# A Fourier tower on one core: rows of T by way of DRAM, five V slots, convolution two units ahead

## The diff under test

The rows of T are stored to a new DRAM tensor td, ordered by ky (with a constant matrix rows_t whose columns are in that order), and loaded into T in ten loads of two ky each; TensorE waits for each pair's load. The weights of the next layer are loaded at the start of the pixel phase instead of before its fourth group. VS has five slots instead of four. The three convolution matmuls of a unit are a stage of their own (conv), two units ahead of its z; the first unit's split and conv come ahead of the spectral phase in layers 1 to 3. SyncE's loop over groups is now one over units.

```diff
@@ tower_stages
     for layer in range(LAYERS):
         last = layer == LAYERS - 1
+        if layer > 0:
+            yield layer, "split", 0, 0
+            yield layer, "conv", 0, 0
         for i in range(PAIRS + 2):
...
-        yield layer, "split", 0, 0
+        if layer == 0:
+            yield layer, "split", 0, 0
+            yield layer, "conv", 0, 0
+        yield layer, "split", 0, 1
+        yield layer, "conv", 0, 1
         for n in range(UNITS * GROUPS):
             u, g = n // GROUPS, n % GROUPS
-            if n + 1 < UNITS * GROUPS:
-                yield layer, "split", (n + 1) // GROUPS, (n + 1) % GROUPS
+            if n + 2 < UNITS * GROUPS:
+                yield layer, "split", (n + 2) // GROUPS, (n + 2) % GROUPS
             yield layer, "z", u, g
...
+            if n + 2 < UNITS * GROUPS:
+                yield layer, "conv", (n + 2) // GROUPS, (n + 2) % GROUPS
...
-V_SLOTS = 4
+V_SLOTS = 5
...
+            "rows_t": rows.transpose(0, 1, 4, 2, 3).reshape(128, 80).astype(f),
...
+    td = nc.dram_tensor("td", (MODES, UNITS, 4, 4, 512), F32, kind="Internal").ap()
...
@@ sync
             for layer in range(LAYERS):
 
+                if layer > 0:
+                    for r in range(4):
+                        sp.wait_ge(u_out[r], (q * FORWARD + layer) * (16 * UNITS))
+                    for i in range(PAIRS):
+                        src = td[2 * i:2 * i + 2].rearrange("k u a r n -> (u a r) k n")
+                        sp.dma_start(T[:, 2 * i:2 * i + 2, :], src).then_inc(t_in[i], 16)
                 for i in range(PAIRS):
...
-                for u in range(UNITS + 2):
-                    if 2 <= u + 1 < UNITS:
-
-                        sp.wait_ge(z_filled, q * Z_USES + Z_AT[(layer, "z", u - 1, 3)] + 1)
-                        sp.dma_start(UT[:, (u + 1) % 2, :, :], vd[:, u + 1]).then_inc(v_in[(u + 1) % 2], 16)
-                    if u == 3 and layer + 1 < LAYERS:
-                        sp.wait_ge(mix_emptied, q * MIX_USES + 2 + MIX_AT[(layer, "mix", PAIRS - 1, 0)] + 1)
-                        load_weights(layer + 1)
+                if layer + 1 < LAYERS:
+                    sp.wait_ge(mix_emptied, q * MIX_USES + 2 + MIX_AT[(layer, "mix", PAIRS - 1, 0)] + 1)
+                    load_weights(layer + 1)
+                for n in range(8, GROUPS * UNITS + 5):
+                    if n % 4 == 0 and n < GROUPS * UNITS:
+
+                        u = n // 4
+                        sp.wait_ge(z_filled, q * Z_USES + Z_AT[(layer, "z", u - 2, 3)] + 1)
+                        sp.dma_start(UT[:, u % 2, :, :], vd[:, u]).then_inc(v_in[u % 2], 16)
                     if layer == LAYERS - 1:
                         continue
-                    for n in range(4 * u - 5, 4 * u - 1):
-                        if not 0 <= n < 4 * UNITS:
-                            continue
-                        v, r = n // 4, n % 4
+                    for v, r in [((n - 5) // 4, (n - 5) % 4)] if n > 8 else [(0, 0), (0, 1), (0, 2), (0, 3)]:
                         sp.wait_ge(rows_emptied, q * ROWS_USES + 2 + ROWS_AT[(layer, "rows", v, r)] + 1)
-                        sp.dma_start(T[16 * v + r:16 * v + 16:4, :, :], U[:, r, :]).then_inc(u_out[r], 16)
+                        sp.dma_start(td[:, v, :, r, :], U[:, r, :]).then_inc(u_out[r], 16)
@@ tensor
                 elif kind == "spec":
-                    if a == 0:
-
-                        for r in range(4):
-                            pe.wait_ge(u_out[r], (q * FORWARD + layer) * (16 * UNITS))
+                    pe.wait_ge(t_in[a], (q * FORWARD + layer) * 16)
...
+                elif kind == "conv":
+                    at = Z_AT[(layer, "z", a, b)]
+                    pe.wait_ge(z_emptied, q * Z_USES + at + 1)
+                    pe.wait_ge(x_split, q * Z_USES + at + 1)
+                    for k, (data, weight) in enumerate(PRODUCTS):
...
+                        mm = pe.matmul(z_banks[at % 2][:, :], lhs, rhs, start=(k == 0), stop=False)
+                    mm.then_inc(convolved, 1)
...
-                    pe.matmul(r_banks[ROWS_AT[stage] % 2][0:80, :], rows_c[:, 0:80], XT[:, a % 2, b, :], start=True, stop=True) \
+                    pe.matmul(r_banks[ROWS_AT[stage] % 2][0:80, :], rows_t[:, :], XT[:, a % 2, b, :], start=True, stop=True) \
@@ vector, split
-                    dve.wait_ge(z_emptied, q * Z_USES + Z_AT[key] + 1)
                     if layer == 0:
+
                         dve.wait_ge(planes_in, (q + 1) * (16 * GROUPS))
+                    if Z_AT[key] >= 2:
+
+                        dve.wait_ge(convolved, q * Z_USES + Z_AT[key] - 1)
```

More of the change, by code:

```diff
@@ L163, in tower @@
     rows_c, spec_c = sb("rows_c", [128, WIDE]), sb("spec_c", [128, 2, 2, WIDE])
-    spec_t, cols_t, pix_t = sb("spec_t", [128, 64]), sb("cols_t", [128, 128]), sb("pix_t", [80, 128])
+    rows_t, spec_t, cols_t, pix_t = sb("rows_t", [128, 80]), sb("spec_t", [128, 64]), sb("cols_t", [128, 128]), sb("pix_t", [80, 128])
     ident = sb("ident", [128, 128])
@@ L185, in tower @@
     p_filled, p_emptied = sem("p_filled"), sem("p_emptied")
-    z_filled, z_emptied = sem("z_filled"), sem("z_emptied")
+    z_filled, z_emptied, convolved = sem("z_filled"), sem("z_emptied"), sem("convolved")
     h_filled, h_emptied = sem("h_filled"), sem("h_emptied")
@@ L193, in tower @@
     first_out = [sem(f"first_out{k}") for k in range(V_SLOTS)]
+    t_in = [sem(f"t_in{i}") for i in range(PAIRS)]
     u_out = [sem(f"u_out{r}") for r in range(4)]
@@ L198, in tower @@
     const_loads = [(rows_c[:, :], d["rows"]), (spec_c[:, :, :, :], d["spec"].rearrange("p (a b n) -> p a b n", a=2, b=2)),
-                   (spec_t[:, :], d["spec_t"]), (cols_t[:, :], d["cols_t"]), (pix_t[:, :], d["pix_t"]),
+                   (rows_t[:, :], d["rows_t"]), (spec_t[:, :], d["spec_t"]), (cols_t[:, :], d["cols_t"]), (pix_t[:, :], d["pix_t"]),
                    (conv_w, d["conv_w"].rearrange("p l n -> p (l n)")), (conv_b[:, :], d["conv_b"]),
@@ L374, in _ @@
                         pe.matmul(h_banks[kyh][:, :], cols_t[rows, :], GT[rows, a % 2, :], start=True, stop=True).then_inc(h_filled, 1)
+                elif kind == "conv":
[3 more added lines that the diff above has]
+                    for k, (data, weight) in enumerate(PRODUCTS):
+                        lhs, rhs = conv_r[:, weight, 128 * layer:128 * layer + 128], XS[:, at % 2, data, :]
+                        if layer == 0:
+                            lhs, rhs = conv0_w[:, weight, :], rhs[0:16]
+                        mm = pe.matmul(z_banks[at % 2][:, :], lhs, rhs, start=(k == 0), stop=False)
+                    mm.then_inc(convolved, 1)
                 elif kind == "z":
@@ L381, in _ @@
                         pe.wait_ge(v_in[a % 2], ((q * LAYERS + layer) * per_layer + (a + 1) // 2) * 16)
[L382 to L390, removed]
+                    zb = z_banks[Z_AT[stage] % 2]
                     for r in range(4):
```

## The program it belongs to

```python
def _spectral_conv(x, w):                       # M1 = M2 = 20
    x_ft = jnp.fft.rfft2(x, norm='ortho')
    out = jnp.einsum('bixy,ioxy->boxy', x_ft[:, :, :M1, :M2], w.astype(x_ft.dtype))
    out_ft = jnp.zeros((B, w.shape[1], H, W // 2 + 1), dtype=x_ft.dtype)
    out_ft = out_ft.at[:, :, :M1, :M2].set(out)
    return jnp.fft.irfft2(out_ft, s=(H, W), norm='ortho')
x = coords @ fc0_w + fc0_b
for sw, cw, cb in ((sw0, cw0, cb0), (sw1, cw1, cb1), (sw2, cw2, cb2), (sw3, cw3, cb3)):
    x1 = _spectral_conv(x, sw)
    x2 = jnp.einsum('bchw,oc->bohw', x, cw) + cb[None, :, None, None]
    x = _gelu(x1 + x2)
x = _gelu(x @ fc1_w + fc1_b)
return (x @ fc2_w + fc2_b)[..., 0]
```

## The kernel as it stood

| | before |
|---|---|
| median of 3 runs | 3327.11 us (3306.03 to 3327.81) |
| profiled execution, its own time | 3336.05 us |
| its span | 3334.4 us |
| PE busy | 2736.6 us, 82% |
| DVE busy / ACT busy | 1464.7 us / 1094.1 us |
| mean granted clock of TensorE | 0.892 of full speed |
| PE idle before z_bank matmuls (L390), until DMA UT<-VS | 72.5 us |
| PE idle before p_bank matmuls (L352), until DMA T<-U | 106.2 us |
| PE idle before L390, until a load of UT from vd (L251) | 22.9 us, 18 times |
| moved by DMA | 277.23 MB, mean 83 GB/s |

### One profiled run, no edit

The page is one execution under the profiler, slowest core; times in us unless marked ns, Lnnn a source line. Parts: engine busy times, 40 slices in busy tenths (PEclk is TensorE's granted clock), DMA queues, the critical chain, the costliest instruction groups (busy, mean ns, idle before and its releaser), DMA issues. The chain is left out here.

```text
span 3334.4 us, 69305 instructions
## 1 busy us (share of the span) xinstructions
PE 2736.6 (82%) x26194; PEld 1766.1 (53%) x26194; DVE 1464.7 (44%) x2754; ACT 1094.1 (33%) x1772; POOL 267.5 (8%) x471
## 2 busy tenths in 40 slices
PE   6979898989897888897888988888889566676767
PEld 4647464556474655564655555555655244444444
DVE  3435353324353433343444333444443256565656
ACT  1323243513242334232333442333334322222222
POOL 1010101110101011101010211010101100000000
PEclk8989898969898999798998997999999888888888
DMA  5434343334343433243433333433432200000000
GB/s 137 105 106 110 110 111 106 76 92 106 106 113 113 111 100 79 93 107 112 110 118 96 104 73 107 104 119 100 132 104 82 60 4 4 3 4 3 4 0 3
DMA packets 141760, 277.23 MB, mean 83 GB/s; under 512 B 33808, under 2 KB 55840, under 8 KB 131696
## 3 DMA queue, kind: packets, MB, share of 16 engines
q1 hardware_dynamic: 121584, 260.08, 28.2%
q0 software_dynamic: 19840, 12.69, 1.4%
HBM read 113.23 MB, written 85.98 MB: 60 GB/s over the span
## 5 line engine op out<-in xcount | busy, mean ns | idle before, releaser
L392 PEld LDWEIGHTS z_bank<-pix_t,UT 80*128 80x128 f32 x4096 | 565.7, 203 | 90.7 <-issue 53.7
L441 ACT ACTIVATE X<-z_bank,conv_b 128x512 f32<-128x512 f32 x512 | 351.4, 686 | 796.6 <-PE z_bank L392 796.6
L392 PE MATMUL z_bank<-pix_t,UT 80*128 80x128 f32 x4096 | 593.9, 291 | 0.0
L502 DVE COPY XT<-p_bank 128x512 f32<-128x512 f32 x384 | 264.3, 691 | 533.7 <-PE p_bank L399 533.7
L390 PE MATMUL z_bank<-XS,conv_r 128*128 128x512 f32 x1152 | 384.7, 444 | 88.4 <-DMA UT<-VS 72.5
L404 PE MATMUL r_bank<-XT,rows_c 128*80 128x512 f32 x768 | 404.5, 615 | 28.4 <-ACT U L448 26.5
L480 DVE CAST XS<-X 128x512 fp32r<-128x512 f32 (+1 forms) x512 | 212.4, 415 | 369.5 <-ACT X L441 369.5
L438 ACT ACTIVATE VS<-h_bank 128x512 f32<-128x512 f32 x320 | 174.0, 595 | 588.2 <-PE h_bank L374 556.2
L482 DVE TENSOR_TENSOR XS<-X,XS 128x512 fp32r<-128x512 f32 (+1 forms) x512 | 352.7, 689 | 17.5
L279 POOL DMA_DIRECT2D UT<-VS x320 | 183.1, 572 | 1980.9 <-ACT VS L438 1951.0
L390 PEld LDWEIGHTS z_bank<-XS,conv_r 128*128 128x128 f32 x1152 | 199.2, 200 | 212.8 <-issue 125.6
(11 more groups left out here) (177 smaller groups left out, 2217.7 us busy)
## 6 DMA issues: line engine op xcount, KB each, us to landing
vd<-VS SPq DMA_DIRECT2D x320, 256.0 KB, 2.7
UT<-vd SPq DMA_DIRECT2D x112, 640.0 KB
T<-U SPq DMA_DIRECT2D x384, 160.0 KB
W<-in_spec_w SPq DMA_DIRECT2D x128, 200.0 KB, 9.9
UT<-VS POOLq DMA_DIRECT2D x320, 32.0 KB, 3.2
XP<-in_x_pix SPq DMA_DIRECT2D x4, 1024.0 KB, 5.3
X<-in_x_planes SPq DMA_DIRECT2D x16, 256.0 KB, 9.6
tok<-Y POOLq DMA_DIRECT2D x128, 8.0 KB, 1.9
```

The lines of the kernel that those rows point to most:

```text
L392: mm = pe.matmul(zb[:, 128 * r:128 * r + 128], UT[:, a % 2, r, 128 * b:128 * b + 128], pix_t[:, :], start=False, stop=(r == 3))
L441: act.activation(X[:, b, 4 * a:4 * a + 4, :], z_banks[Z_AT[stage] % 2][:, :].rearrange("p (r w) -> p r w", r=4), ACT.Gelu, bias=conv_b[:, ...
L502: copy = dve.tensor_copy(XT[:, a % 2, :, 128 * b:128 * b + 128], bank[:, :].rearrange("p (r n) -> p r n", r=4))
```

## A guess before measuring

The prediction took TensorE to set the pace in the changed phase, one unit every 2.9 us, idling at late tile loads. Sum: 3327 + 372 - 93 = about 3605 us, range 3480 to 3750.

## Measured

The kernel now needs 19.0% more time.

| | before | after |
|---|---|---|
| median | 3320.7 us (3306.03 to 3327.81) | 3951.12 us (3935.98 to 3962.06) |
| ratio, 95% interval | 1 | 1.1902 [1.1839, 1.1965] |
| profiled execution, its span | 3334.4 us | 3954.9 us |
| PE busy | 2736.6 us | 2965.5 us |
| mean granted clock | 0.892 | 0.826 |

The kernel before has one run more here than in the table ahead of the prediction. The changed kernel is 19% slower, 630 us. TensorE does the same 26194 matmuls. First the head of the page after: busy time, then the 40 slices.

The account below looks back on a forecast made before the run.

Parts of the forecast that it names:

- Where the load stands, and how often: SyncE's loop: UT load for group u (from 3) behind unit 4u-1's rows step; 5 in each of 12 layers, 60 late loads.
- What one late load costs: Pixel phase: TensorE idles about 4.5 us and loses 1.8 us to the clock; 60 x 6.2 = 372 us.
- The landing: Late UT load: 640 KB takes 4.0 to 5 us, estimated from the 5.3 us of a 1,024 KB load.
- The clock: TensorE behind each late load: rows matmul takes 2.00 instead of 1.02 us; with its followers 1.8 us are lost.
- The gains: Weights no longer holding up row stores, tile waits, clock, and two convolutions filling idle time: 93 us off the sum.
- The weights at the start of the phase: Pixel phase: row stores no longer held up, 28.4 us, about 23 us of tile waits, some 22 us of clock.
- The two convolutions ahead: TensorE: two convolutions per layer fill idle time, a gain of about 20 us.
- the 22 us of clock: TensorE: some 22 us won through the clock, counted with the row-store and tile waits that the weights caused.
- The detour of T: T through DRAM: store plus 512 KB load, about 8.5 us against 8.4 before; counted as nothing.
- The rival that the prediction named: Late UT loads: tile lands within about 2 us, clock holds, each costs under 1 us; about 3290 us; faster by over 1%: 0.04.

## Looking back

### Why the prediction was wrong in size and right in mechanism

**The main cause, shown.** The changed kernel is 630 us slower because SyncE issues the load of each 640 KB tile of spectrum rows (UT) from group 3 on only behind the store of the rows that are made in the unit directly ahead of the tile's first use. TensorE then waits 60 times (5 groups, 3 layers, 4 quarters), 7.75 us each, 465.0 us in all, and runs at half the clock behind each wait. With that load alone moved one group earlier the changed kernel took 3283.88 us, 0.9828 [0.9795, 0.9861] of the kernel before. With that load alone made late in the kernel before, it took 4070.73 us beside 3342.19 us.

**Where the load stands, and how often: right.** The prediction read from SyncE's loop that the load of group u stands behind the rows step that runs in unit 4u-1, and counted 60 late loads. The trace has 60 waits.

**What one late load costs: the step that failed.** The prediction priced it at 6.2 us, 4.5 of idle and 1.8 of clock (rounded), 372 us in all. Measured against the kernel with the load early it is 465.0 us of idle and 2965.5 - 2765.8 = 199.7 us of busy time, 11.1 us each, 665 us in all. Both terms were too small. This is 293 of the 346 us between the forecast of 3605 us and the measured 3951 us.

- *The landing.* It was scaled down by bytes from a 1,024 KB load into 128 partitions that took 5.3 us, to 4.0 to 5 us. From issue to the next matmul it was 7.41 us. Cutting the late loads to 320 KB in 40 partitions shortened a stretch of idle from 7.75 to 5.41 us; 512 KB in 64 partitions gave 5.26 us. So the time does not go by total bytes. Among these loads it goes by the bytes per DMA engine: in the trace 10 packets are most often in flight with 80 or 40 partitions and 16 with 64, so that the tile puts 64 KB on each of 10 engines (inferred, since the trace does not number them), as much as the 1,024 KB load puts on each of 16. Read so, that load allowed no less than 5.3 us. The other 2.1 us of the 7.41 are not explained: the packets of the 1,024 KB load began 1.0 us after its issue and ended after 4.5 to 4.8 us, those of the tile began after 1.6 us and ended after 6.7 us.
- *The clock.* The 1.8 us came from what followed an idle of 3.21 us. Measured it is 3.3 us by the totals. The granted clock was 0.50 to 0.57 in the 4 us after each wait of one phase, and in its timeline the unit behind the wait took 4.8 to 5.7 us where 2.9 is normal, so about 2.4 us are seen right there. The clock record of the trace places the rest. Behind 50 of the 60 waits TensorE did 3.5 to 6.7 us of its work at half clock, 5.1 us on average, which loses about 2.5 us. Behind the other 10, all in the first layer of a quarter, the clock stayed at half for 16 to 23 us of work, two and a half to nearly four units, which loses about 8 us. Two of these ten (length, busy time of the engines, granted clock, DMA share, GB/s):

```profile
1040.60:1056.50 15.90, 15.88 (x45) 10.06 (x46) 2.38 (x4) 3.25 (x5) 0.00 (x0) 0.50 0.08 21
935.20:958.00 22.80, 22.78 (x65) 14.51 (x65) 5.07 (x9) 5.07 (x8) 0.00 (x0) 0.50 0.08 22
```

Why it stayed low in those ten, and not in the other ten of the first layers, is not shown. A longer idle alone did not cost more clock: with waits of 5.41 us the busy time gives (2918.3 - 2765.8) / 60 = 2.5 us, as much as the 50 waits of 7.75 us.

**The gains: 93 us forecast, 58 found.** With the load early, the kernel was 58 us below the one before, 3283.88 against 3342.19 us. The weights at the start of the phase were put at 73 us; moving them back cost 39 us, because the tile loads, once issued early, had slack even behind the weights, and only the row stores were held up (ScalarE's wait on them 65.1 against 10.2 us). The two convolutions ahead and the new way of T were put at 20 us and nothing. The waits they act on fell by 23 us (T) and by 33 us (first rows of UT), but new small ones came, among them 20 us for the convolution on a free z bank. And the 22 us of clock that the forecast counted on do not show: TensorE was busy for 2765.8 us, against 2736.6 us in the profile of the kernel before, with a mean granted clock of 0.886 against 0.892. (Those two profiles are from different sets of runs, in which the kernel before itself took 3342.2 and 3320.7 us, so part of the 29 us may be the set.) Which of the parts earned what was not separated.

**The detour of T: right that it costs nothing.** The wait ahead of a spectral phase was 83.5 / 12 = 7.0 us against 106.2 / 12 = 8.9 us, although 63 MB more are moved. The forecast had 8.5 against 8.4 us.

**The rival that the prediction named** (the tile lands within about 2 us and the clock holds) did not come about: even half of a tile left TensorE waiting 5.41 us on average, and the granted clock was at half when TensorE went on behind each of the 60 waits of the changed kernel.

### What to carry to other kernels

When a loop that issues transfers is regrouped, list for each load the last wait that stands ahead of it in the queue's own order, and compare that point with the first use: here the double buffer was worth nothing once its load was issued behind the last step before the use. Price a late load from a row of the same shape, with the number of DMA engines that its partitions allow, and add what the clock loses in the work behind such a wait, read from the same phase. A change of several parts can hide a gain: here 1.7% faster without the one misplaced load, 19% slower with it.

### What the runs showed of the hardware that was not expected

- 512 KB into 64 partitions landed as soon as 320 KB into 40 (waits of 5.26 and 5.41 us), and 640 KB into 80 took 2.3 us longer than either; the DMA share in the middle of a load was 0.72 to 0.75, 0.51 to 0.58 and 0.60, and the packets most often in flight at once were 16, 10 and 10.
- The busy time lost to the clock did not go by the length of the idle: about 2.5 us behind waits of 5.4 us, and 2.5 us behind 50 of the 60 waits of 7.75 us; behind the other 10 it was about 8 us, with the granted clock at 0.50 through 16 to 23 us of work.
